# A convolution and mixture-of-experts block: start-up order, pad copies and routing steps placed differently

**Trace summary.** The page is one execution under the profiler, slowest core; times in us unless marked ns, Lnnn a source line. Parts: engine busy times, 40 slices in busy tenths (PEclk is TensorE's granted clock), DMA queues, the critical chain, the costliest instruction groups (busy, mean ns, idle before and its releaser), DMA issues.

```text
span 190.7 us, 4678 instructions
## 1 busy us (share of the span) xinstructions
PE 177.1 (93%) x1260; PEld 156.3 (82%) x1260; DVE 121.5 (64%) x492; ACT 115.8 (61%) x252; POOL 125.8 (66%) x143
## 2 busy tenths in 40 slices
PE   6999899999999789999999999999999999999950
PEld 6776698988898657878998889899899899898840
DVE  6548988666876769875655646556565565555530
ACT  3488777778871156646666656666666766667430
POOL 6504084888877686775777757664467778777675
PEclk9999999999999999999999999999999999999996
DMA  6999950111101254425455776554224555552110
GB/s 192 304 400 388 376 161 16 47 43 45 58 32 59 61 143 119 144 101 138 147 175 172 227 187 178 163 164 136 83 60 110 148 142 168 160 138 82 56 41 30
DMA packets 22408, 26.69 MB, mean 140 GB/s; under 512 B 4064, under 2 KB 16996, under 8 KB 22384
## 3 DMA queue, kind: packets, MB, share of 16 engines
q1 hardware_dynamic: 18032, 17.72, 32.0%
q0 software_dynamic: 4064, 8.60, 13.2%
q10 hardware_dynamic: 288, 0.07, 0.2%
HBM read 16.16 MB, written 11.41 MB: 145 GB/s over the span
## 4 chain that ended last, share of the span: by engine, by line
PE 72%; issue 8%; ACT 7%; DVE 5%; POOL 5%; DVEq 0%; POOLq 0%; ACTq 0%
PE ps_y L460 16%; PE ps_gu L442 9%; PE ps_gu L432 9%; PE ps_gu L437 9%; PE ps_h L450 8%; PE ps_gu L361 8%; PE ps_z L421 4%; ACT pad L557 4%; POOL out L1069 3%; PE ps_gu L334 3%; POOL zsa L1047 2%; PE ps_y L318 2%; ACT zr L562 1%; PE ps_y L324 1%; DVE hh L907 1%
## 5 line engine op out<-in xcount | busy, mean ns | idle before, releaser
L1056 POOL DMA_INDIRECT zsb<-zt x38 | 37.0, 973 | 19.7 <-DMA zsb<-zt 9.5
L1069 POOL DMA_INDIRECT out<-zt x38 | 36.9, 972 | 14.4 <-issue 10.4
L596 ACT ACTIVATE sg<-ps_gu,zt 128x256 f32<-128x256 f32 x76 | 36.0, 474 | 16.0 <-PE ps_gu L442 12.0
L907 DVE TENSOR_TENSOR hh<-ps_gu,sg 128x512 f32<-128x512 f32 x38 | 26.3, 691 | 28.6 <-ACT sg L596 28.5
L460 PEld LDWEIGHTS ps_y<-wall,hT 128*128 128x128 f32 x304 | 39.4, 191 | 4.7 <-issue 2.0
L460 PE MATMUL ps_y<-wall,hT 128*128 x304 | 40.3, 275 | 1.5 <-ACT hT L603 1.5
L1047 POOL DMA_INDIRECT zsa<-zr x32 | 31.7, 991 | 13.0 <-issue 6.6
L432 PE MATMUL ps_gu<-wall,z_hi 128*128 x76 | 33.5, 440 | 0.5 <-ACT z_hi L590 0.5
L915 DVE SCALAR_TENSOR_TENSOR zt<-ps_y,zt 128x128 f32<-128x128 f32 x76 | 23.1, 346 | 16.1 <-PE ps_y L460 16.1
L361 PE MATMUL ps_gu<-pad,ckw 128*128 128x128 f32 x256 | 31.9, 276 | 1.4 <-ACT pad L557 1.4
L361 PEld LDWEIGHTS ps_gu<-pad,ckw 128*128 128x128 f32 x256 | 29.9, 191 | 3.6 <-ACT pad L557 2.8
(11 more groups left out here) (158 smaller groups left out, 228.2 us busy)
## 6 DMA issues: line engine op xcount, KB each, us to landing
zt<-zsb SPq DMA_DIRECT2D x38, 131.0 KB, 2.2
zt<-zsa SPq DMA_DIRECT2D x38, 67.0 KB, 2.2
xt<-x_rows SPq DMA_DIRECT2D x8, 256.0 KB, 8.1
ew<-gate_up_w SPq DMA_DIRECT2D x8, 256.0 KB, 7.8
xp<-x_pairs SPq DMA_DIRECT2D x8, 256.0 KB, 8.9
zsb<-nulls SPq DMA_DIRECT2D x8, 131.0 KB, 7.0
ckw<-conv_k SPq DMA_DIRECT2D x2, 512.0 KB, 7.7
wall<-down_w SPq DMA_DIRECT2D x1, 1024.0 KB, 11.8
```

What stands on the lines that cost most here:

```text
L596: nc.scalar.activation(sg[u % 2][:, s, :], ps_gu[u % 2][:, s * N:s * N + H], ACT.Silu, scale=zt[:, u % RING, s, RSTD:RSTD + 1]).then_inc(s ...
L907: nc.vector.tensor_tensor(hh[u % 2][:], ps_gu[u % 2].rearrange("p (s c) -> p s c", s=2)[:, :, H:2 * H], sg[u % 2][:], ALU.mult).then_inc(h ...
L1056: nc.gpsimd.indirect_dma_start(zsb, bass.IndirectOffsetOnAxis(row[:, SLOT_B:SLOT_B + 1].bitcast(U32), 0), row, None, bounds_check=last_row ...
L1069: nc.gpsimd.indirect_dma_start(out, bass.IndirectOffsetOnAxis(row[:, TOKEN:TOKEN + 1].bitcast(U32), 0), row[:, ACC:ACC + P], None, bounds_ ...
```

**Timings so far.**

- median of 3: 192.44 us (192.23 to 192.53)
- profiled execution: 192.44 us, its span 190.7 us
- granted TensorE clock: 0.992
- TensorE matmul: 177.1 us busy, 93%
- VectorE: 121.5 us, 64%
- ScalarE: 115.8 us, 61%
- GpSimd: 125.8 us, 66%

**Reference program.**

```python
x = x + relu(grouped_conv3x3(_ln_c(x), kernel, groups=8) + bias)     # x: (16, 16, 16, 128), f32, NHWC
t = x.reshape(16, 256, 128)

def _moe(x, router_w, w_gate, w_up, w_down):       # applied to _ln_t(t); E = 8, H = 256, K = 2
    flat = x.reshape(-1, d)
    logits = flat @ router_w.T
    topk_vals, topk_idx = jax.lax.top_k(logits, K)
    topk_w = jax.nn.softmax(topk_vals, axis=-1)
    dense_w = jnp.zeros((s, E), dtype=flat.dtype).at[jnp.arange(s)[:, None], topk_idx].add(topk_w)
    g = jnp.einsum('sd,edh->esh', flat, w_gate)
    u = jnp.einsum('sd,edh->esh', flat, w_up)
    y = jnp.einsum('esh,ehd->esd', jax.nn.silu(g) * u, w_down)
    out = jnp.einsum('esd,se->sd', y, dense_w)
    return out.reshape(bsz, seq, d)

t = t + _moe(_ln_t(t), ...)
return t.reshape(16, 16, 16, 128)
```

**Patch.** TensorE's list begins with 11 instead of 7 matmuls on the identity, centres experts 0 and 1 before it transposes chunk 0, and expert 3 between the transposes of chunk 1 and the second half of chunk 0's convolution. The router's centred block is in another bank. VectorE computes the shift of chunk 0 only after the statistics of chunk 1; it moves the statistics of the later chunks and the low parts of the weights; in each round it takes the token statistics ahead of the top two, and scales the gap of a chunk at the end of its round rather than in the next one. ScalarE makes four pad copies in a row, with the rows copied after them, and normalises chunk 1 behind two of the weight copies. GpSimd takes a half-rstd between the second and third scatter of every chunk, chunk 4 too. One conv load is issued one place sooner.

```diff
--- before.py
+++ after.py
@@ -151,7 +151,7 @@
         ps_t = [ps_gu1[:, 0:N], ps_gu1[:, N:2 * N]]
         ps_gu = [ps_gu0[:], ps_gu1[:]]
         ps_y = [ps_y0[:], ps_y1[:]]
-        ps_rw = ps_y1[:, P:P + QUADS * E]
+        ps_rw = ps_gu0[:, 0:QUADS * E]
         ps_table = ps_z[:, 2 * P:N]
         ps_c = [ps_t[0], ps_t[1], ps_h[:], ps_y1[:]] * 2
         ps_route = [(ps_h[:], ps_y1[:])[(b - LAST - 1) % 2] for b in range(len(BATCHES))]
@@ -241,8 +241,8 @@
             load_gate_up(0)
             load_gate_up(1)
             load_x(1)
+            load_conv(0)
             load_gate_up(2)
-            load_conv(0)
             load_xp(0)
             load_conv(1)
             load_gate_up(3)
@@ -327,8 +327,6 @@
 
             def centre(e):
                 pe.wait_ge(ew_loaded[e], 16)
-                if e == 3:
-                    pe.wait_ge(rwp_ready, 4)
                 if e > 3:
                     pe.wait_ge(w_lo_ready, e - 3)
                 nc.tensor.matmul(ps_c[e], cmat[:], ew[:, e], start=True, stop=True).then_inc(centred, 1)
@@ -463,13 +461,14 @@
                 last.then_inc(yps_ready, 1)
 
             pe.wait_ge(ident_ready, 1)
-            keep_warm(ps_y1, 7)
+            keep_warm(ps_y1, 11)
             centre_router()
             centre(0)
+            centre(1)
             transpose_x(0)
-            centre(1)
             centre(2)
             pe.wait_ge(ck_loaded[0], 16)
+            pe.wait_ge(rwp_ready, 4)
             pe.wait_ge(bias_ready, 2)
             pe.wait_ge(pick_ready, 1)
             for n in range(CHUNKS):
@@ -484,6 +483,7 @@
                 if n >= 1:
                     rows_and_logits(n - 1)
                 if n == 0:
+                    centre(3)
                     pe.wait_ge(ck_loaded[1], 16)
                 if n < CHUNKS - 1:
                     conv(n, 1)
@@ -492,7 +492,7 @@
                     table(0, entry1, 2, T1)
                     conv(n, 1, range(3, HB))
                 if n == 0:
-                    for e in range(3, E):
+                    for e in range(4, E):
                         centre(e)
 
             keep_warm(ps_y0, 2)
@@ -548,12 +548,11 @@
                                                 ACT.Identity, bias=nmr1[:, i:i + 1], scale=rstd1[:, i:i + 1])
                 last.then_inc(xn_ready, 1)
 
-            def fill_pad(n, first, last):
-                if first == 0:
-                    act.wait_ge(xnT_ready, n + 1)
-                    if n >= 2:
-                        act.wait_ge(conv_ready, CH * (n - 1))
-                for rows, below, right in corners[first:last]:
+            def fill_pad(n):
+                act.wait_ge(xnT_ready, n + 1)
+                if n >= 2:
+                    act.wait_ge(conv_ready, CH * (n - 1))
+                for rows, below, right in corners[0:2 if n == 0 else 4]:
                     nc.scalar.copy(pad[n % 2][rows, :, below:below + PR, right:right + PC],
                                    ps_x[n % 2][rows, :].rearrange(banded, q=QUADS * IMG, j=PR)).then_inc(padded_act, 1)
 
@@ -609,26 +608,24 @@
             normalise_x(0)
             router_blocks()
             act.wait_ge(pads_zeroed, 2)
-            fill_pad(0, 0, 2)
-            normalise_x(1)
+            fill_pad(0)
             weight_heads(0)
             weight_heads(1)
+            normalise_x(1)
+            weight_heads(2)
             for n in range(CHUNKS):
                 if n >= 2:
                     weigh(n - 2)
                 if n + 1 < CHUNKS:
-                    fill_pad(n + 1, 0, 2)
+                    fill_pad(n + 1)
+                if n == 0:
+                    weight_heads(3)
                 if n >= 1:
                     copy_rows(n - 1)
-                if n + 1 < CHUNKS:
-                    fill_pad(n + 1, 2, 4)
-                if n == 0:
-                    for e in range(2, 6):
-                        weight_heads(e)
                 if n + 2 < CHUNKS:
                     normalise_x(n + 2)
                 if n == 0:
-                    for e in range(6, E):
+                    for e in range(4, E):
                         weight_heads(e)
             weigh(LAST - 1)
             copy_rows(CHUNKS - 1)
@@ -685,8 +682,6 @@
                 nc.vector.tensor_copy(bias_m[:], bias_1[:]).then_inc(bias_step, 1)
                 dve.wait_ge(bias_step, 3)
                 nc.vector.tensor_tensor(bias_2[:], bias_1[:], bias_m[:], ALU.subtract).then_inc(bias_step, 1)
-
-            def bias_blocks():
                 nc.vector.tensor_copy(bias_w[QC:2 * QC, :], bias_m[QC:2 * QC, :]).then_inc(bias_ready, 1)
                 dve.wait_ge(bias_step, 4)
                 nc.vector.tensor_copy(bias_w[2 * QC:P, :], bias_2[2 * QC:P, :]).then_inc(bias_ready, 1)
@@ -935,60 +930,53 @@
             stats_x(0)
             variance_x(0)
             bias_pieces()
-            shift_x(0)
-            bias_blocks()
             stats_x(1)
             variance_x(1)
+            shift_x(0)
+            dve.wait_ge(upper_made, 2)
+            nc.vector.tensor_copy(upper[:], upper_f[:]).then_inc(upper_ready, 1)
+            shift_x(1)
             dve.wait_ge(pads_zeroed, 2)
             fill_rest_of_first()
-            shift_x(1)
-            dve.wait_ge(upper_made, 2)
-            nc.vector.tensor_copy(upper[:], upper_f[:]).then_inc(upper_ready, 1)
             weight_tails(0)
+            weight_tails(1)
             stats_x(2)
-            weight_tails(1)
+            weight_tails(2)
             stats_x(3)
             variance_x(2)
-            weight_tails(2)
-            weight_tails(3)
             dve.wait_ge(consts_ready, 1)
             dve.wait_ge(iod_ready, 5)
             rounding_constants()
             for n in range(CHUNKS):
                 if n == 1:
                     residual(0, 1)
-                    variance_x(3)
-                    stats_x(6)
-                    stats_x(7)
-                    variance_x(4)
                 if n == 2:
                     shift_x(3)
                 if n == 3:
                     shift_x(4)
+                if 1 <= n <= 2:
+                    stats_x(2 * n + 2)
+                    stats_x(2 * n + 3)
+                    variance_x(n + 2)
                 residual(n, 0)
                 if n == 0:
                     shift_x(2)
-                    weight_tails(4)
-                    stats_x(4)
-                    weight_tails(5)
-                    weight_tails(6)
-                    stats_x(5)
-                    weight_tails(7)
+                    for e in range(3, E):
+                        weight_tails(e)
                 if n >= 2:
-                    scale_gap(n - 2)
                     slots(n - 2)
                     write_weights(n - 2)
                 if n == CHUNKS - 1:
                     early_row()
                 if n >= 1:
-                    top_two(n - 1)
                     stats_t(n - 1)
                     variance_t(n - 1)
+                    top_two(n - 1)
                     residual(n, 1)
                     order_pair(n - 1)
+                    scale_gap(n - 1)
                 if n == CHUNKS - 2:
                     early_table()
-            scale_gap(LAST - 1)
             slots(LAST - 1)
             z_tails(0)
             write_weights(LAST - 1)
@@ -1110,13 +1098,12 @@
             nc.gpsimd.memset(nulls[:, SLOT_A:TOKEN + 1].bitcast(U32), NOWHERE).then_inc(nulls_ready, 1)
             pool.wait_ge(ids_ready, 1)
             rstd_x(3)
+            half_rstd_t(0)
             rstd_x(4)
-            half_rstd_t(0)
             for n in range(CHUNKS - 1):
-                ahead = TT if n == EARLY else TT // 2
-                dispatch(n, 0, ahead)
+                dispatch(n, 0, TT // 2)
                 half_rstd_t(n + 1)
-                dispatch(n, ahead, TT)
+                dispatch(n, TT // 2, TT)
             dispatch(CHUNKS - 1, 0, TT)
             for u in range(U2):
                 if 2 <= u < U2 - 1:
```

**After the run.** New time over old: 1.0157, so slower.

The kernel after took 195.13 us (median of 4, 194.65 to 196.02) against 192.49 us (192.23 to 192.90): 2.64 us more, a ratio of 1.0157 with a 95% interval of 1.0124 to 1.0191. It is slower.

What follows compares the result with a forecast made beforehand. The prediction took TensorE, busy 93% of the span, as the bound, with the change acting only ahead of stage two. It summed 2.0 - 0.6 + 0.6 = +2.0 us, thus 194.4 us, in a range of 193.0 to 195.8 us.

Steps and rivals of the forecast that it cites:

- three terms: Whole kernel: the start adds 2.0 us, the rounds gain 0.6 us, the boundary to stage two adds 0.6 us.
- The start costs 2.0 us: Start: identity matmuls and chunk 0's late shift delay its transposes from 8.51 to about 10.5; overlapping delays, charged 2.0 us once.
- The wait for chunk 0's residual goes away: Start, TensorE: this wait disappears, taking back the up to 1 us from chunk 1's normalisation behind two weight copies.
- The rounds gain 0.6 us: Rounds: the 0.29 us pad-copy wait can go, at most 0.3 times 5; mask waits replace it, so 0.6 us credited.
- GpSimd can't catch up: Rounds: four scatters and one half-rstd fill GpSimd's 6.2 us round without slack, so no delay is recovered.
- A half-rstd before chunk 4's last scatter costs 0.6 us: Boundary: 1.05 us plus 0.2 us goes ahead of that scatter; about half is hidden, leaving +0.6 us.
- Stage two shifts as a whole: Stage two: unchanged and limited by TensorE, so it only starts later, adding no cost of its own.

Runs made afterwards that it cites:

- the kernel with the swap alone: The kernel before with the token statistics put ahead of the top two and nothing else; ratio 0.9984 (0.9943 to 1.0024).

**Why the prediction was right in size and partly wrong in mechanism.**

**The main cause.** The kernel became 2.64 us slower because both halves of the change let stage two begin later, 3.0 us in all in the profiled executions (71.14 instead of 68.14 us). With the start alone changed the kernel took 1.0% more than the one before (0.65 to 1.38%), and stage two began 1.35 us later; with everything but the start changed it took 1.2% more (0.91 to 1.55%), and stage two began 1.59 us later. The two delays make up the 3.0 us; the two costs in time are together more than the 1.6% of the whole, which stays in part open. The forecast of +2.0 us (194.4 us, 193.0 to 195.8) held the measured 195.13 us, but partly by luck: one of its three terms had the wrong sign.

**"The start costs 2.0 us": right in kind and about right in size, but not by the path that was forecast.** The 1.0% are about 2 us. In the trace of that kernel 1.35 us of delay reached stage two, and the granted clock was 0.53 to 0.62 from 68 to 72 us, where it was 1.00 before the change. One trace fixes such a delay only roughly: chunk 1's convolution began at 19.28 to 20.13 us in the three kernels with the old start and at 20.78 to 22.78 us in the six with the new one. The eight more identity records took 1.70 us, against a forecast of 1.9. The forecast took the delay of chunk 0's transposes (1.63 us in the kernel after) as the delay of everything; chunk 0's convolution was only 0.87 us late, and 0.71 us of that TensorE waited for VectorE's half of the pad copies. Nor was this delay what counted. With chunk 0's shift put back ahead of the statistics of chunk 1, its convolution started at 11.56 us, as before the change, and yet the second half of chunk 1's convolution started at 26.48 us, no sooner than the 26.23 us with the shift late, and no gain in time could be seen (1.18% over the one before, 0.4 to 1.9%). TensorE waited 2.2 us there for the residual on VectorE, which stood behind the low parts of the weights. By the traces these are late because ScalarE now makes four of its weight copies behind the normalisation of chunk 2 instead of two; that was read, not tried.

**"The wait for chunk 0's residual goes away": right for the whole change, but lent.** From chunk 1's to chunk 2's convolution it took 5.50 us instead of 6.65, because the statistics of later chunks had moved out of VectorE's way; with the start alone changed the wait stayed, 1.13 us. The statistics were paid for later: GpSimd's rsqrt for chunks 6 and 7 (1.64 us) then ran late, just ahead of the first scatter, which was 2.82 us late while chunk 2's convolution was 0.29 us late. With these statistics put back the long round of 7.3 us was gone, the way from chunk 1's convolution to the first loads was only 0.4 us shorter, and the kernel was no faster (1.76% over).

**"The rounds gain 0.6 us": the step that failed, in sign.** With everything but the start changed, the rounds and what comes behind them lost 1.59 us and 1.2% of the time. The forecast saw that TensorE would wait for the mask instead of the pad copy, but priced it as one late operation and credited a gain. In the trace it is a ring over two engines (scaled gap, tanh, four pad copies, rows copy, token statistics, top two, mask, next scaled gap), which took 6.32 us a round where a round took 6.21. The ordinary rounds lose only 0.1 us each by it; 0.6 us are lost in the last round (6.38 instead of 5.77 us), and 1.1 us in the one round of 7.31 us, in which the gap waited for a late half-rstd. Moving the statistics ahead of the top two in the kernel before, and nothing else, changed nothing (ratio 0.9984). In the changed order it is otherwise: the way from chunk 1's convolution to the last mask took 40.8 to 40.9 us in two kernels with the top two behind the statistics, and 38.4 to 38.6 us in three with it put back. With VectorE's old order and the undivided scatter put back into the changed kernel, the way from chunk 1's convolution to the first loads shrank from 45.40 to 44.18 us (43.79 before the change). All this was seen in traces; the effect on the time stays unconfirmed, since with the top two alone put back the kernel took 0.98% over the one before (0.60 to 1.37%), and this interval overlaps that of the whole change.

**"GpSimd can't catch up": right.** From the first scatter to the start of chunk 4's last it took 28.78 us before and 29.71 after, and the first scatter was 2.82 us late. The scatters landed only 0.3 us before the table, so without the ring they would soon have been the limit themselves. With the top two alone put back, TensorE's waits for the mask nearly vanished, but it waited 3.3 us for the first loads, which hang on these scatters; about 1.7 us of that were a late landing in that one execution, of unknown cause.

**"A half-rstd before chunk 4's last scatter costs 0.6 us": wrong place, and a row misread.** The first loads had started 4.37 us after that scatter began (59.55 to 63.92 us) and 3.4 us after it ended, and the table had come 1.1 us behind the landing. After the change the last scatter was 3.75 us late, but it still landed 0.3 us before the table that the loads need as well, so it cost nothing beyond the table's delay. With the top two put back and the split undone as well, the kernel took 3.28% more than the one before, against 0.98% with the top two alone: TensorE waited 3.2 us for the table, since the gap scaling had been moved in front of it and needs that half-rstd.

**"Stage two shifts as a whole": fits, but is not shown to the tenth.** It took 122.6 us in the profiled execution before and 124.0 us in that of the changed kernel, which was 1.73 us slower than its median. Had two of the timed runs of the changed kernel (spans of 193.2 and 193.6 us) begun stage two at the same 71.14 us, it would have taken 122.1 and 122.5 us in them.

**What to carry to other kernels.**

In a kernel of in-order lists, follow a moved operation until the path closes: if what it delays feeds, over other engines, the next round of itself, its cost can come again in every round, and no single wait shows it. Here it was 0.1 us in an ordinary round and 0.6 us in a round in which TensorE had less to do. Judge an early start by the next place where engines meet: here TensorE's early convolution only waited longer for the residual. And before an odd-looking order is undone, look for what waits on it; here the split scatter and the moved gap scaling belonged together.

**What the runs showed of the hardware that was not expected.**

TensorE's granted clock fell to 0.50, the lower of its two levels, behind stretches in which TensorE waited, but not behind all of them. After a wait of 2.2 us for a residual it was 0.50 from 27 to 30 us, and two convolution halves took 3.29 and 2.19 us instead of 1.95, which is 1.58 us more. Behind the boundary it was 0.50 from 68 to 72 us in the run that had VectorE's order put back, and 0.50 from 68 to 70 us in the kernel with the swap alone, whose time was that of the kernel before and which had waited 1.25 us for its last residual. In the profiled executions of the kernels before and after it stayed at 1.00 there, though the latter had waited 1.53 us for the same residual. The Trainium skill, "TensorE: Matmul & The Clock Gate", section "What's actually happening", gives TensorE 1.2 GHz when idle or cold and 2.4 GHz when busy; these traces agree on the two levels, with 0.50 behind the wait and 1.00 later. So a wait that a reordering adds can cost more than its length, and whether it does varied between traces.

TensorE's first matmuls did not always run at one speed either. The first four records of centring took 1.96 us in the kernel after and 3.47 us in the one that only had its later statistics put back, and chunk 0's transposes began at 10.14 and at 11.42 us. The profile shows a granted clock of 1.00 in both, so what made the difference stays open.

The x load of chunk 1 varied as well: VectorE began chunk 1's statistics anywhere between 6.60 and 7.56 us in these traces. An order that puts chunk 0's shift behind them takes over that spread.
